# An image tower's spectral layers without the idle matmuls ahead of the inverse column product

**Profiler page.** One profiled execution on the slowest core, in us unless ns is written; L12 is line 12 of the kernel. 1 busy time (PEld: TensorE's weight loads), 2 busy tenths in 40 slices (PEclk: granted clock), 3 DMA queues, 4 the chain that ended last, 5 costly groups with the idle time before them and its releaser, 6 DMA issues.

```text
span 443.2 us, 20307 instructions; the slowest of 8 cores (436.8 to 443.2 us)
## 1 busy us (share of the span) xinstructions
PE 412.2 (93%) x9441; PEld 296.4 (67%) x9441; DVE 248.6 (56%) x439; ACT 200.9 (45%) x305; POOL 224.9 (51%) x170
## 2 busy tenths in 40 slices
PE   8998899999989999998999999987999999899992
PEld 3574688999548889993688899935785222344461
DVE  3665587537476848374678374834560000785677
ACT  1631545860024568310244781102447999536551
POOL 3792698975809987956298977300012000131043
PEclk9999999999999999999999999999999999999997
DMA  7825000020240000303300010046000000000000
GB/s 135 212 71 160 35 5 5 9 92 4 55 157 4 4 10 3 93 4 90 124 3 4 10 32 6 3 114 213 4 5 3 2 1 1 0 0 1 1 1 24
DMA packets 10500, 18.89 MB, mean 43 GB/s; under 512 B 4488, under 2 KB 6064, under 8 KB 10288
## 3 DMA queue, kind: packets, MB, share of 16 engines
q1 hardware_dynamic: 7984, 16.22, 12.5%
q10 hardware_dynamic: 2240, 1.34, 1.4%
q0 software_dynamic: 192, 0.03, 0.1%
HBM read 10.78 MB, written 0.26 MB: 25 GB/s over the span
## 4 chain that ended last, share of the span: by engine, by line
PE 72%; DVE 15%; DMA 3%; SPq 3%; issue 3%; ACT 2%; ACTq 0%; DVEq 0%
PE ps L1098 15%; PE ps L999 9%; PE ps L1017 9%; PE ps L1083 8%; PE ps L1068 8%; PE ps L1049 5%; PE ps L1152 4%; PE ps L1136 4%; DMA modes<-modes 3%; SPq L388 3%; PE ps L1078 3%; DVE arena L1240 3%; PE ps L915 2%; DVE arena L791 1%; DVE arena L1307 1%
## 5 line engine op out<-in xcount | busy, mean ns | idle before, releaser
L1217 ACT ACTIVATE arena<-ps,arena 128x1024 f32<-128x1024 f32 x64 | 71.1, 1115 | 124.4 <-PE ps L1098 124.3
L319 POOL TENSOR_TENSOR modes<-arena 128x512 f32<-128x512 f32 (+1 forms) x78 | 103.8, 1369 | 40.1 <-ACT arena L1217 40.1
L1307 DVE STREAM_TRANSPOSE arena<-ps 128x512 f32<-128x512 f32 x128 | 83.7, 695 | 66.1 <-PE ps L1068 60.3
L1098 PEld LDWEIGHTS ps<-arena 64*64 64x64 f32 x4096 | 86.2, 136 | 28.0 <-issue 13.3
L1098 PE MATMUL ps<-arena 64*64 64x64 f32 x4096 | 81.0, 221 | 6.8 <-issue 4.3
L1240 DVE STREAM_TRANSPOSE arena<-modes 128x1024 f32<-128x1024 f32 x42 | 49.0, 1211 | 24.0 <-PE ps L999 22.2
L1068 PE MATMUL ps<-modes,arena 40*64 40x320 f32 x512 | 56.0, 440 | 4.3 <-DMA modes<-modes 4.2
L1083 PE MATMUL ps<-arena 64*64 64x512 f32 x384 | 58.5, 601 | 0.0
L999 PE MATMUL ps<-arena 128*64 128x80 f32 x1536 | 55.3, 233 | 1.7 <-DVE arena L1240 0.9
L999 PEld LDWEIGHTS ps<-arena 128*64 128x64 f32 x1536 | 54.0, 138 | 2.8 <-DVE arena L1240 1.4
L1198 ACT ACTIVATE modes<-ps 128x320 f32<-128x320 f32 x96 | 45.9, 484 | 9.1 <-PE ps L999 3.6
(11 more groups left out here) (165 smaller groups left out, 481.9 us busy)
## 6 DMA issues: line engine op xcount, KB each, us to landing
modes<-modes SPq DMA_DIRECT2D x56, 100.0 KB
arena<-sw SPq DMA_DIRECT2D x7, 640.0 KB, 5.6
arena<-tail_w SPq DMA_DIRECT2D x1, 1804.5 KB, 9.9
arena<-sw SPq DMA_DIRECT2D x4, 320.0 KB, 4.0
modes<-modes ACTq DMA_DIRECT2D x8, 100.0 KB
arena<-x SPq DMA_DIRECT2D x16, 48.0 KB
modes<-sw SPq DMA_DIRECT2D x1, 640.0 KB, 11.2
arena<-x ACTq DMA_DIRECT2D x2, 192.0 KB, 6.1
```

The lines of the kernel that those rows point to most:

```text
L319: nc.gpsimd.tensor_tensor(fold_buffer(u, q).rearrange("p (h w) -> p h w", w=32)[:, rows], src[:, 0, rows], src[:, 1, rows], ALU.subtract i ...
L1098: m = mm(bank(OUT_PAIRS[n % 3] + i)[cols, 64 * h:64 * h + 64], z_row(n // 4, a ^ i, z0)[q], back_w[q, q], start=False, stop=h == 7)
L1217: nc.scalar.activation(dst, src, ACT.Gelu, bias=cb if l else cb_raw[:, 0:1]).then_inc(x_ready, 2)
L1307: nc.vector.transpose(z_place(half, jh, jl, oh), bank(z_banks(n)[jh])).then_inc(z_sb, 1)
```

**Starting point.**

| what | us |
|---|---|
| time, median of 3 runs | 448.37 (448.19 to 450.38) |
| the profiled execution's own time | 445.04 |
| its span, slowest core (core 1) | 443.2 |
| spans of the other cores | 436.8 to 442.6 |
| TensorE busy | 412.2 (93%) |
| idle matmuls of L1109, 38 records for 19 matmuls | 17.3 |
| idle before L1068, released by the DMA into V | 4.2 |
| mean granted clock, core by core | 0.985 to 0.996 |

**Computes.**

```python
def _spectral_conv(x, w):                       # M1 = M2 = 20
    x_ft = jnp.fft.rfft2(x, norm='ortho')
    out = jnp.einsum('bixy,ioxy->boxy', x_ft[:, :, :M1, :M2], w.astype(x_ft.dtype))
    out_ft = jnp.zeros((B, w.shape[1], H, W // 2 + 1), dtype=x_ft.dtype)
    out_ft = out_ft.at[:, :, :M1, :M2].set(out)
    return jnp.fft.irfft2(out_ft, s=(H, W), norm='ortho')
...
for sw, cw, cb in ((sw0, cw0, cb0), (sw1, cw1, cb1), (sw2, cw2, cb2), (sw3, cw3, cb3)):
    x1 = _spectral_conv(x, sw)
    x2 = jnp.einsum('bchw,oc->bohw', x, cw) + cb[None, :, None, None]
    x = _gelu(x1 + x2)
```

**Change tried.** The loop of idle matmuls is taken out in all four layers. The waits ahead of it (`wait_copied`, `layer_w`, `consts`) stay, and so does everything else.

```diff
                 if l == 0:
                     raw_channels()
                     pe.wait_ge(consts, 16 * NCONST)
-                for _ in range(5 if l else 4):
-                    mm(bank(1), back_w, over_both, start=True, stop=True)
                 back_over_h(0)
                 back_over_h(1)
                 if l == 0:
```

**Effect.** The kernel now needs 1.2% more time.

Without the idle matmuls the kernel takes 453.44 us (452.59 to 453.96), beside 448.28 us for the kernel before (447.37 to 450.38), each the median of four: a ratio of 1.0116, with a 95% interval of 1.0081 to 1.0150. The profiled execution of before (445.04 us) was a quick one, so the two profiles lie further apart (453.60 less 445.04, 8.6 us) than the medians.

A forecast was written before the change was run, and what follows sets the result against it. TensorE was taken to wait for V's load, then run nearly gapless, so its losses there delay the end. Clock falls of about 1.0 us a layer gave 448.4 + 4.1 = 452.5 us, range 448.8 to 457.

The forecast's parts named there:

- the idle matmuls lay off the path: TensorE's wait for V after the mixing: removing 4.5 us of idle matmuls (3.7 in layer 0) gains nothing.
- a few tenths of a microsecond sooner: First small products behind the mixing: start slightly earlier at most, swallowed by the wait for V's load.
- a gap of about 5 us halves the clock: TensorE's wait for V: with nothing to do there, its clock is down to 1.2 GHz when it resumes.
- about 1.0 us a layer and 4 us in all: Slowest core, TensorE work behind the wait: net loss from the lower clock, counted over four layers.
- one fall on another core: Core 7's inverse products, after a 3.2 us gap: one clock fall takes 1.7 us of full-speed work.
- The other side: Wait for V in each layer: clock stays at 2.4 GHz, nothing lost, 448.3 us; within 0.5% had chance 0.18.

**Why the prediction was right, and where it was mis-sized.**

The main cause of the 5.2 us: without the idle matmuls TensorE stands idle for 4.4 to 4.7 us in layers 1 to 3 while the mixed modes are on their way into V, and for about 3 us in layer 0; its granted clock falls from 2.4 to 1.2 GHz in every layer and on every core, and the inverse column products and 1x1 products behind the wait run at the low clock. On the slowest core of the profile the clock was at 0.50 from about 117.9 to 128.1 us in layer 1. The interval from the end of the mixing (the product ahead of the wait) to the first inverse row products grew by 1.8, 1.6, 1.4 and 1.9 us in layers 0 to 3 in the mean of the cores, 6.7 us in sum. With the idle matmuls out in layer 0 alone the kernel took 0.43% more and this sum grew by 2.3 us, with them out in layers 1 to 3 alone 0.70% and 4.4 us; together that is about the whole, 1.16% and 6.7 us.

- That the idle matmuls lay off the path, in a wait that a DMA ends: right in the main. TensorE's wait for V rose from 4.2 to 18.2 us, and the first product behind it started 4.44 us after the mixing, not 5.28. The forecast allowed for a few tenths of a microsecond sooner, worth nothing in the end. On core 1 it was 0.84 us in layer 1, and in the mean of the cores 2.7 us over the four layers: the idle matmuls had lasted past the landing of V's first part and held up the first product. So they were partly on the path, and a term put at nothing was worth 0.7 us a layer.
- That a gap of about 5 us halves the clock: right, in each of 32 cases (four layers, eight cores). It was inferred from the kernel's tail, where the clock fell 3.9 us after the last matmul. In the gap it fell 1.2 to 4.5 us after the mixing's last products, on core 1 in layer 1 after 1.3.
- That it costs about 1.0 us a layer and 4 us in all: the mis-sized term. It was priced by one fall on another core, 1.7 us of full-speed work. After the change core 1 has a mean clock of 0.82 over 28 us of layer 1, that is 0.18 x 28 = 5.0 us of full-speed work, three times as much. More than half of it lies in waits: from the first product behind the wait to the inverse row products it took 2.30 us more there. In the mean of layers and cores that is 9.4 / 4 = 2.4 us, of which the earlier start gave back 0.7, so that 1.7 us a layer is left (6.7 / 4).
- The forecast of 452.5 us was nevertheless near the measured 453.4, and this is partly luck: two terms that were off, the price of a fall and the earlier start, pull against each other. The 5.2 us themselves rest on four executions of the kernel before. Twenty-one more, taken beside the later kernels on two chips, have medians of 447.4 (sixteen) and 446.9 us (five), beside which 453.4 us is 6.0 and 6.5 us more, near the 6.7 us of the intervals.
- The other side, a clock that stays up and no loss, had been given 0.18: no core showed it in any layer.
- A rival that the forecast didn't name, that the loss comes from the instructions that vanish, is out: with the same number of idle matmuls, of 8 columns each, the clock fell in every layer of every core as well, the kernel took 452.0 and 454.8 us, and 5.1 of the 6.7 us stayed.

The low clock behind a DMA wait is told in the Trainium skill, "TensorE: Matmul & The Clock Gate", section "HAM oscillation — how this bites in real kernels": each round of work behind the wait starts throttled, and the extra time is half of the throttled time. This case's trace agrees with the first: the granted clock was 0.50 when the first product behind the wait started in 31 of the 32 cases, and fell with its start in the other. By the second, an estimate, the 10.1 us at the low clock in layer 1 of core 1 would cost 5.0 us. The trace has 2.30 us more behind the wait, 1.46 us with the earlier start, since much of the 10.1 us was waiting anyway.

What stays open: kernels with some of the idle matmuls left lose more than their waits show. With two in each layer the kernel took 1.65% more (0.95 to 2.36%), with one less in each 1.15%, though the intervals grew by 4.1 and 1.9 us only. Part of this is the metric: in the mean of the eight cores' spans they lost 6.2 and 4.1 us, and the slowest core, which the time goes by, lost more. In both the stretch of layer 0's inverse row products was longer by 2.2 and 1.3 us, with stalls of up to 3.3 us that nothing in the profile releases; as four matmuls of 256 columns in place of two of 512 it was 0.4 us longer only. The kernel before has such stalls as well, up to 3.2 us (core 7, layer 3), and they differ from core to core, so whether the edits moved them isn't shown by one profiled execution of each. What holds TensorE there wasn't tried. These stalls are no part of the change's own main loss, where that stretch was 35.4 us against 34.6, but some 0.8 us of it may be of their kind.

**What to carry to other kernels.**

Idle matmuls in a wait are no waste where the work behind the wait is on the path: look at the granted clock behind each wait of TensorE before taking them out, and price a fall by the stretch until the clock is back, less what of it is waiting. Filling half of a wait isn't half as good: with two idle matmuls left in each layer the fall came later, in the midst of the work, and 4.1 of 6.7 us were still lost; with one taken out the clock fell in 11 of 32 layers. A fill can also be too long: here it held up the first product by 0.3 to 1.2 us a layer, and yet one idle matmul less was slower, since a second wait follows behind the first product and the clock fell behind that one in some layers. Price each wait alone, since the losses of the layers added up to that of all.

**What the runs showed of the hardware that wasn't expected.**

- The clock can fall with no long gap at all: after gaps of 1.83 and 1.14 us with 0.76 us of work between, and after 1.09 us behind 0.76 us of work. It fell 1.4 and 0.7 us after TensorE had gone back to work behind the last of these gaps.
- Once down, it stayed for 6.8 us or more (in one case 17) in the kernel without idle matmuls, whose work behind the fall is broken by waits, against 3.4 us for the fall on core 7 of the kernel before (1.7 us of full-speed work), with unbroken work behind it.
- TensorE has stalls of up to 3.7 us that the profile puts down to "issue", in the kernel before as in the others, on some cores and not on others. Some are followed by a fall (0.58 and 0.56 in the 4 us behind a stall of 3.26 us), some aren't (1.00 in the 4 us behind one of 2.34 us, core 0, layer 3 of the kernel without idle matmuls).
